# A two-layer graph network on one core: the edge and target matmuls of the second layer issued as two halves of 64 edges

### Which function is being tuned?

```python
def _mlp(x, W1, b1, W2, b2):
    return jnp.dot(jax.nn.relu(jnp.dot(x, W1) + b1), W2) + b2
source_x = jnp.take(node_x, sources, axis=0)
target_x = jnp.take(node_x, targets, axis=0)
message_in = jnp.concatenate((source_x, target_x, edge_x), axis=1)
message_x = _mlp(message_in, msg_W1, msg_b1, msg_W2, msg_b2)
agg = jax.ops.segment_sum(message_x, targets, num_segments=num_nodes)
update_in = jnp.concatenate((agg, node_x), axis=1)
return _mlp(update_in, upd_W1, upd_b1, upd_W2, upd_b2)
```

### What was edited?

Each of the eight matmuls of a step, which had all 128 edges of a tile as its stationary columns, becomes two: edges 0 to 63 write partitions 0 to 63 of the PSUM bank, edges 64 to 127 write partitions 64 to 127. The moving side (`wb`, 64 columns) is the same for both.

```diff
                     for t in range(T):
                         if t % 4 == 0:
                             pe.wait_ge(eoT_ready, 2 * n + t // 4 + 1)
-                        ins = TT.matmul(psum[:, 2 + k % 2, t * D:(t + 1) * D], eoT[:, k % 2, t, :], wb[:, k, :],
-                                        start=True, stop=True)
+                        for half in (0, D):
+                            ins = TT.matmul(psum[half:half + D, 2 + k % 2, t * D:(t + 1) * D], eoT[:, k % 2, t, half:half + D],
+                                            wb[:, k, :], start=True, stop=True)
                     ins.then_inc(pre_done, 1)
```

### Where does the old version spend its time?

The page is one execution under the profiler, slowest core; times in us unless marked ns, Lnnn a source line. Parts: engine busy times, 40 slices in busy tenths (PEclk is TensorE's granted clock), DMA queues, the critical chain, the costliest instruction groups (busy, mean ns, idle before and its releaser), DMA issues.

```text
span 2360.0 us, 72737 instructions
## 1 busy us (share of the span) xinstructions
PE 2148.9 (91%) x23689; PEld 1935.2 (82%) x23690; DVE 1690.4 (72%) x4590; ACT 1143.2 (48%) x2411; POOL 1654.0 (70%) x1577
## 2 busy tenths in 40 slices
PE   2255999999999759999999999999999999999998
PEld 1143788887888659999999999999999999999995
DVE  8866788887888676666666666666666666666663
ACT  0003888888888644444444444444444444444442
POOL 5476777777777126777777777777777777777771
PEclk7566999999999879999999999999999999999999
DMA  2001111111112033333333333333333333333332
GB/s 74 1 1 42 26 27 27 27 27 29 27 25 28 6 86 65 73 74 74 74 74 74 74 74 74 74 74 74 74 74 74 74 74 74 74 74 74 74 75 41
DMA packets 346918, 133.36 MB, mean 57 GB/s; under 512 B 305501, under 2 KB 322755, under 8 KB 346787
## 3 DMA queue, kind: packets, MB, share of 16 engines
q1 hardware_dynamic: 298980, 82.66, 15.6%
q0 software_dynamic: 47808, 49.05, 11.1%
HBM read 124.04 MB, written 7.52 MB: 56 GB/s over the span
## 4 chain that ended last, share of the span: by engine, by line
PE 86%; DVE 7%; issue 3%; POOL 2%; ACT 1%; DMA 1%; DVEq 0%; SPq 0%; PEld 0%; POOLq 0%; PEldq 0%; ACTq 0%
PE psum L1759 17%; PE psum L1701 14%; PE psum L1570 12%; PE psum L1773 12%; PE psum L1602 9%; PE psum L1692 8%; PE psum L1711 5%; PE psum L1591 2%; PE psum L1737 2%; POOL rows L684 2%; PE psum L1726 1%; PE psum L1581 1%; PE psum L1537 1%; DVE work L830 1%; PE psum L1831 1%
## 5 line engine op out<-in xcount | busy, mean ns | idle before, releaser
L684 POOL DMA_INDIRECT rows<-a_rows,idx x1078 | 1110.4, 1030 | 378.9 <-issue 369.5
L1339 ACT ACTIVATE hT<-psum 128x392 bf16<-128x392 f32 x1152 | 510.6, 501 | 105.3 <-PE psum L1602 98.2
L684 POOL DMA_INDIRECT rows<-g_rows,idx x416 | 430.9, 1036 | 149.1 <-issue 125.7
L1570 PE MATMUL psum<-work,hT 128*128 128x192 bf16 x3528 | 455.0, 246 | 0.3 <-ACT hT L1339 0.3
L1759 PE MATMUL psum<-edge_index,H 128*128 128x192 bf16 x4802 | 429.2, 246 | 1.8 <-DVE H L1109 1.7
L1392 ACT ACTIVATE eoT<-psum 128x512 f32<-128x512 f32 x392 | 213.7, 602 | 404.9 <-PE psum L1692 404.8
L1759 PEld LDWEIGHTS psum<-edge_index,H 128*128 128x128 bf16 x4802 | 398.3, 99 | 3.4 <-issue 1.9
L1570 PEld LDWEIGHTS psum<-work,hT 128*128 128x128 bf16 x3528 | 323.5, 99 | 70.7 <-issue 1.0
L1602 PE MATMUL psum<-Z,one_lo 128*128 128x392 f16 x1152 | 364.8, 338 | 17.0 <-DVE Z L946 16.8
L1701 PE MATMUL psum<-wb,eoT 128*128 128x64 f32 x3136 | 374.4, 273 | 0.0
L1701 PEld LDWEIGHTS psum<-wb,eoT 128*128 128x128 f32 x3136 | 365.6, 192 | 0.1
(11 more groups left out here) (272 smaller groups left out, 2012.6 us busy)
## 6 DMA issues: line engine op xcount, KB each, us to landing
work<-in_edge_attr_dram SPq DMA_DIRECT2D x392, 128.0 KB
rows<-a_rows,idx POOLq DMA_INDIRECT x1078
Z<-slot_code SPq DMA_DIRECT2D x98, 160.0 KB, 3.1
rows<-g_rows,idx POOLq DMA_INDIRECT x416
idx<-src_by_tile SPq DMA_DIRECT2D x200, 4.0 KB
wb<-b_rows SPq DMA_DIRECT2D x196, 16.0 KB
g_rows<-Y SPq DMA_DIRECT2D x1, 1600.0 KB, 8.9
a_rows<-Y SPq DMA_DIRECT2D x6, 256.0 KB, 2.6
```

What stands on the lines that cost most here:

```text
L684: pool.indirect_dma_start(out=rows[:, k, t, :], out_offset=None, in_=table, in_offset=bass.IndirectOffsetOnAxis(ap=idx[:, k, t:t + 1], axis=0)
L1339: nc.scalar.activation(counts[:, j % 2, :, t * SLOTS:(t + 1) * SLOTS], psum[:, t % 4, 0:KEYS].rearrange("p (h m) -> p h m", m=SLOTS), ACT.Copy
L1570: ins = TT.matmul(psum[:, 4 + (j + 1) % 2, 0:NPART * D], counts[:, (j + 1) % 2, h, :], gtab[:, h, :, :].rearrange("p k d -> p (k d)"), sta ...
```

### How fast was the old version?

| what | value |
|---|---|
| time, median of 3 runs | 2360.42 us (2358.78 to 2361.4) |
| span of the profiled execution | 2360.0 us |
| TensorE busy (PE) | 2148.9 us, 91% |
| VectorE busy (DVE) | 1690.4 us, 72% |
| GpSimd busy (POOL) | 1654.0 us, 70% |
| ScalarE busy (ACT) | 1143.2 us, 48% |
| matmuls of the changed line L1701 | 3,136 instructions, 374.4 us |
| indirect gathers of the second layer, L684 | 1,078, 1110.4 us |

### Faster or slower?

Change in run time: -1.1%.

| | before | after |
|---|---|---|
| time, median (lowest to highest), us | 2359.61 (2358.78 to 2361.4) | 2335.32 (2333.39 to 2337.02) |
| ratio to before, 95% interval | | 0.9894 (0.988 to 0.9908) |
| span of the profiled execution, us | 2360.0 | 2331.6 |
| one turn of four steps, us | 29.41 | 28.90 |
| gathers of the second layer: mean ns, sum us | 1030, 1110.4 | 1010, 1088.9 |

The changed kernel is 24.3 us faster, 1.06%.

The account below looks back on a forecast made before the run. TensorE and GpSimd were both taken as nearly full in the second layer, with GpSimd's gathers the bound after the change. Only perhaps 6 us of index waiting would go, giving 2,354 us, range 2,336 to 2,363.

Parts of the forecast that it names:

- Where TensorE's gain went: Second layer: TensorE's freed time turns into waits for gathered rows, as GpSimd's 1,078 gathers need about 1,434 us regardless.
- The estimate of 115 us for TensorE: Changed matmuls of the second layer: about 0.6 us of TensorE freed in each of 196 steps, some 115 us.
- The wait for indices: GpSimd's gathers, second layer: faster TensorE removes waiting caused by a row buffer freed late, at most 9.4 us, perhaps 6.
- The step that failed: Second layer's gathers: mean 1.029 us over a 0.94 floor; excess stays with VectorE's work unchanged, a few per cent either way.
- The rival way to slower: Changed line: half-width instructions keep full-width cadence, 3.8 us a step, 1.9 more, ending near 2,730 us; chance of slower 0.07.

### Why was the prediction wrong in size and right in kind?

The forecast was 2,354 us (2,336 to 2,363), 6 us faster. Measured were 2335.3 us, 24.3 us faster, just under the range. The engine that limits the changed kernel was named rightly; most of the gain came by a term that the sum had put at nothing.

**The main cause of the outcome.** After the change the second layer lasts as long as GpSimd needs to issue its 1,078 indirect gathers, and those gathers became shorter: 1010 ns instead of 1030 ns in the mean. That is 21.5 us in sum, of the 27.5 us by which the last gather started earlier in the two traces; 4.1 us less idle time and a start 1.7 us earlier are the rest. TensorE's gain was needed to lift its own limit (with a seventh of the gathers left out and no split the kernel still took 2358.6 us), and beyond that it isn't in the time: leaving out another half of the changed matmuls gave 2335.8 us, the same time as the change's 2335.3. Cutting down two operations of VectorE that hold the gathers up shortened these by 38.7 us in sum and the kernel by 39.9 us.

**Where TensorE's gain went: right.** The prediction said that the split frees TensorE but that GpSimd is full as well, so that the gain turns into waits for gathered rows. With three gathers of each turn left out in both kernels, the split was worth 85.8 us (2358.6 to 2272.8 us); with all gathers it was 24.3 us, and VectorE waited 118.3 us for gathered rows. The estimate of 115 us for TensorE was too high. The line's 32 instructions take 1.15 us (1.3 was forecast), but the first narrow weight load waits 0.17 us, and from start to start the line had cost 1.76 us rather than its busy 1.92; that leaves about 100 us, of which 86 were had with the fewer gathers; the waits there point to a loop through VectorE and TensorE, which no run tested.

**The wait for indices: right in size.** Forecast were about 6 us less idle time of GpSimd; it was 4.1 us. The whole forecast gain of 6 us was this term.

**The step that failed** was that the time of the gathers above their floor was taken as unchanged ("it has the same work as before and the excess stays"). The prediction saw that the gathers' mean of 1,030 ns lay above a floor of 0.94 us and supposed VectorE behind it, which the run with two operations of VectorE cut down bears out. But it took the excess to go by how much work VectorE has, and so to be the same after the change. It goes also by when VectorE does it: a gather that started 0.09 us before one of VectorE's two-operand comparisons took 1.83 us, one that started 0.49 us into it took 1.15 us, and those that started 0.2 to 0.9 us before it took 0.94 to 0.96 us. Most of what went lay under VectorE's window one-hots: 132 gathers fell under them before and 68 after, and their excess went from 30.2 to 7.6 us. With the same VectorE work the mean was 1003, 1007, 1010, 1014 and 1030 ns in kernels that differ only in TensorE's instructions (22 gathers a turn in each). One per cent of the mean gather is 11 us of this kernel's time, so the 20 ns were 21.5 us, against the nothing that the sum had for them. The lower end of the range left 18 us for them, and the excess above the floor shrank by more than a fifth (88.5 to 68.8 us over the gathers between 895 and 2,260 us).

The Trainium skill has a mechanism that fits in part, in "SBUF — State Buffer", section "SBUF: two separate sides": VectorE and GpSimd share a pair of ports, an exclusive lock held for a whole instruction, and GpSimd needs it to write the descriptors of its DMAs. The trace agrees that a held gather ends only after VectorE's operation is over: the one of 1.83 us above had the comparison's end 0.91 us after its own start. But the Trainium skill tells of descriptors held up under VectorE's 2-port modes, and has operations with two SBUF inputs take the pair only against a GpSimd operation that reads SBUF; the gathers read their indices (`idx`), and that this is why they are held is not shown. By the Trainium skill the pair also goes to whichever starts first. Here 24 gathers that started 0.09 us before the comparison were held all the same, and the measurement decides. A short comparison had begun just ahead of them, but it had also for 22 others, 0.15 us before the long one, and these took the bare 0.94 us. No run here shows the port itself.

**The rival way to slower** (half-width instructions at the cadence of full-width ones, 3.8 us a step) didn't come: the message sum's 16 instructions in 0.69 us, of the same shape and alternating in the same way, were the right measure. Alternation matters: with four tiles into one half and then four into the other, the same instructions took 1.54 us instead of 1.15.

**What stays open.** Why before the change the timing between the two engines was a bad one, and why GpSimd ran at exactly TensorE's pace with almost no waiting. That the collisions draw it into TensorE's pace was tried by making TensorE 0.9 us a turn slower, and didn't hold there: the gathers became shorter (1007 ns), and GpSimd waited 95.6 us. But with the halves issued four tiles at a time TensorE was full again and GpSimd kept its pace again, at a turn of 28.77 us and gathers of 1003 ns. Two kernels out of three in which TensorE is full show it, so a coupling within some range of paces isn't excluded. The new mean of 1010 ns was therefore not to be computed beforehand from these rows, only bounded.

### What carries over to other kernels?

Before counting on an engine's gain, add up busy time and fixed gaps of every other engine in that stage: an engine that shows 77% busy can be without a pause. When two engines are full at once, a gain on one is worth only what the other can give, and relieving both pays far more (24 us for the split alone, 86 us for it when a seventh of the gathers was gone). Where GpSimd issues the DMAs of a stage that it limits, look at the spread of a DMA's issue time above its floor and at what VectorE runs when the long ones start: that spread moves with any change of the schedule, and belongs into the range of a forecast.

### What did the runs show of the hardware?

- Fp32 matmuls with 64 columns of weights, alternating between the two halves of the array: 32 in 1.15 us, 36 ns each; the same without alternating 1.54 us, 48 ns; full-width ones with 128 columns 16 in 1.92 us, 120 ns each, for the same 64 moving columns and twice the weights. Per tile of 128 edges that is 144, 193 and 240 ns.
- Between a full-width matmul and the first narrow weight load the weight loads paused for 0.16 to 0.17 us (31.6 us over 195 pauses of the changed line, 30.6 us over 193 of the message sum).
- A gather's issue took 0.94 us at the least, with a fixed 0.30 us to the next. The 24 gathers that started 0.09 us ahead of VectorE's two-operand comparison of 0.82 us took 1.76 to 1.84 us; 22 that started 0.15 us ahead of it took 0.94 to 0.95 us. Under a single-operand comparison (0.45 us each, seven in a row) the excess was about 0.17 us a gather.
